# A transformer layer on one core: the attention's loop written out, and the second norms kept in place

**Profile.** One profiled execution on the slowest core, in us unless ns is written; L12 is line 12 of the kernel. 1 busy time (PEld: TensorE's weight loads), 2 busy tenths in 40 slices (PEclk: granted clock), 3 DMA queues, 4 the chain that ended last, 5 costly groups with the idle time before them and its releaser, 6 DMA issues. The chain is left out here.

```text
span 523.2 us, 12524 instructions
## 1 busy us (share of the span) xinstructions
PE 478.3 (91%) x3679; PEld 371.1 (71%) x3679; DVE 375.2 (72%) x919; ACT 298.0 (57%) x738; POOL 350.0 (67%) x581
## 2 busy tenths in 40 slices
PE   3589999999999999989999699588999999999994
PEld 2336777776677677766777466346999999999663
DVE  5388688878878878877888878426766568767446
ACT  2115668767767776876787458432555555555310
POOL 5695887778587867857766504777777277157671
PEclk9659999999999999999999889969999999999998
DMA  5431154313222312524321100113444355344532
GB/s 153 113 89 46 37 165 138 87 51 92 54 59 77 90 36 60 184 75 133 88 61 39 30 0 24 43 45 102 124 135 130 110 145 146 96 142 123 151 91 76
DMA packets 55144, 47.62 MB, mean 91 GB/s; under 512 B 7600, under 2 KB 49712, under 8 KB 55088
## 3 DMA queue, kind: packets, MB, share of 16 engines
q1 hardware_dynamic: 50992, 38.53, 26.5%
q0 software_dynamic: 4096, 8.40, 5.4%
HBM read 16.35 MB, written 17.43 MB: 65 GB/s over the span
## 5 line engine op out<-in xcount | busy, mean ns | idle before, releaser
L834 DVE TENSOR_REDUCE MX<-ps 128x2 f32<-128x512 f32 x256 | 169.6, 687 | 51.3 <-PE ps L1117 48.4
L544 ACT ACTIVATE PR<-ps 128x512 f32<-128x512 f32 x256 | 146.8, 597 | 71.1 <-PE ps L1134 69.8
L1117 PE MATMUL ps<-KZ,QK 96*128 96x512 f32 x256 | 119.9, 475 | 12.6 <-DVE MX L834 7.5
L1134 PE MATMUL ps<-QK,KZ 104*128 104x256 f32 x512 | 114.6, 308 | 4.1 <-DMA QK<-MT 2.5
L1134 PEld LDWEIGHTS ps<-QK,KZ 104*128 104x128 f32 x512 | 89.9, 191 | 36.7 <-issue 17.3
L1380 PE MATMUL ps<-tok,VX 128*128 128x128 f32 x680 | 90.1, 276 | 2.1 <-DVE VX L1027 1.9
L408 POOL DMA_INDIRECT PR<-ys,SLOT x64 | 63.0, 984 | 42.6 <-DMA ys<-late 22.5
L439 POOL TENSOR_SCALAR KZ<-QK,cst 128x256 fp32r<-128x256 f32 x192 | 88.6, 477 | 0.0
L1380 PEld LDWEIGHTS ps<-tok,VX 128*128 128x128 f32 x680 | 82.6, 192 | 2.9 <-DVE VX L1027 2.8
L391 POOL DMA_INDIRECT xs<-XN,SLOT x64 | 62.8, 981 | 19.6 <-issue 19.6
L1117 PEld LDWEIGHTS ps<-KZ,QK 96*128 96x128 f32 x256 | 51.0, 200 | 30.2 <-DVE MX L834 13.4
(11 more groups left out here) (125 smaller groups left out, 632.0 us busy)
## 6 DMA issues: line engine op xcount, KB each, us to landing
QK<-HL SPq DMA_DIRECT2D x192, 64.0 KB, 2.0
HL<-xs SPq DMA_DIRECT2D x27, 192.0 KB
ys<-late SPq DMA_DIRECT2D x27, 192.0 KB
xs<-XF SPq DMA_DIRECT2D x8, 512.0 KB, 3.7
up_raw<-in_w_up SPq DMA_DIRECT2D x9, 256.0 KB, 2.8
out<-X SPq DMA_DIRECT2D x8, 256.0 KB, 2.7
xs<-XF SPq DMA_DIRECT2D x3, 448.0 KB, 3.4
dn_raw<-in_w_down SPq DMA_DIRECT2D x9, 128.0 KB, 2.6
```

Source lines behind the costliest of these rows:

```text
L544: act.activation(PR[:, h % 8, :, :], ps[:, SB + (pb + h) % 3, :].rearrange("p (a t) -> p a t", a=TT), ACT.Exp, scale=SCALE).then_inc(ex_ok, 1)
L834: dve.tensor_reduce(MX[:, qt, 2 * hp:2 * hp + 2], ps[:, SA + u % 2, :].rearrange("p (h k) -> p h k", h=2), op=ALU.max, axis=AX.X).then_inc ...
L1117: mm(ps[:, SA + u % 2, :], QK[0:KA, pa, 0, g, qt * P:(qt + 1) * P], KZ[0:KA, pa, g, j:j + 2, :], start=True, stop=True).then_inc(sa_ok, 1)
L1134: last = mm(ps[:, SB + (pb + h) % 3, kt * S:(kt + 1) * S], KZ[0:KB, pb, g, j, kt * P:(kt + 1) * P], QK[0:KB, pb, 0, g, :], start=True, sto ...
```

**Starting point.**

- median of 3 runs: 525.69 us (525.08 to 526.97)
- profiled execution, its own time: 525.02 us
- its span in the trace: 523.2 us
- mean granted TensorE clock: 0.957
- TensorE busy (PE): 478.3 us, 91%
- VectorE busy (DVE): 375.2 us, 72%
- GpSimd busy (POOL): 350.0 us, 67%
- ScalarE busy (ACT): 298.0 us, 57%
- instructions: 12524

**Task.**

```python
B, S, d = 16, 256, 128              # batches, tokens, width; 16 heads of 8
n = layernorm(x)
q, k, v = (n @ W + b for each of Wq, Wk, Wv), split into heads; q, k = rope(q), rope(k)
x = x + softmax(q @ k.T / sqrt(8)) @ v @ Wo + bo

xf = layernorm(x)                   # the second norm
gates = sigmoid(xf @ Wg)            # 8 experts, two of them for each token
w = the two largest gates of a token, divided by their sum
shared = silu(xf @ Ws1) * (xf @ Ws3) @ Ws2
routed = sum over the two: w * (silu(xf @ We1[e]) * (xf @ We3[e]) @ We2[e])
out = x + (shared + routed) / 3
```

**Patch.** All iterations from -2 to 17 are now written out by a Python loop, so every wait and every offset is a constant. ScalarE writes the second norm of every batch straight into `XN2` and its transpose into `XF`; `keep_tokens`, the buffers `xn2` and `xf`, the semaphore `keep_ok` and all waits on it are gone, and `tok` shrinks from 7 to 3 tiles of 128 columns. TensorE reads `XN2` and `XF` in place of the small buffers. Where code asked whether `i` is an integer, the question is dropped.

```diff
-        tok = sb("tok", [P, 7 * P])
+        tok = sb("tok", [P, 3 * P])
...
-        xn2 = tok[:, 2 * P:4 * P].rearrange("p (a d) -> p a d", a=TT)
-        xf = tok[:, 4 * P:6 * P]
...
-        def run(eng, iteration):
-
-            first = NBUF
-            turns = 2
-            for i in range(-2, first):
-                iteration(i, i % NBUF, stages(i), i)
-            with eng.Fori(first, first + (turns - 1) * NBUF + 1, NBUF) as base:
-                for r in range(NBUF):
-                    iteration(base + r, (first + r) % NBUF, (True,) * 5, first)
-            for i in range(first + turns * NBUF, NB + 2):
-                iteration(i, i % NBUF, stages(i), i)
+        def run(iteration):
+
+            for i in range(-2, NB + 2):
+                iteration(i, i % NBUF, stages(i))
...
             def scatter_ready(g):
 
                 pool.wait_ge(slot_ok, g + 1)
-                pool.wait_ge(keep_ok, min(KEPT, sum(GB[:g + 1])))
...
-            def keep_tokens(t):
-
-                pool.wait_ge(xf_ok, t + 1)
-                pool.tensor_copy(XF[:, bass.ds(t * S, S)], xf)
-                pool.tensor_copy(XN2[:, tiles(t), :], xn2).then_inc(keep_ok, 1)
...
-                if dyn or 3 <= i < KEPT + 3:
-                    keep_tokens(i - 3)
...
                 def second_norm():
                     t = i - 2
-                    kept = isinstance(i, int) and t >= KEPT
                     act.wait_ge(xt2_ok, t + 1)
-                    if kept and t == NB * 3 // 4:
+                    if t == NB * 3 // 4:
                         act.wait_ge(zero_st, 16 * len(ZERO_PARTS))
-                    if not kept and (not isinstance(i, int) or t >= 1):
-                        act.wait_ge(keep_ok, t)
-                    act.activation(XF[:, t * S:(t + 1) * S] if kept else xf, ps[:, PM + 1, 0:S], ACT.Copy).then_inc(xf_ok, 1)
+                    act.activation(XF[:, t * S:(t + 1) * S], ps[:, PM + 1, 0:S], ACT.Copy).then_inc(xf_ok, 1)
...
                 def second_apply():
                     t = i - 2
-                    kept = isinstance(i, int) and t >= KEPT
-                    if not kept and (not isinstance(i, int) or t >= 1):
-                        act.wait_ge(xt2_ok, t)
-                        act.wait_ge(keep_ok, t)
-                    norm_apply(t, X[:, tiles(t), :], XN2[:, tiles(t), :] if kept else xn2, rstd2, nbias2, rs2, xn2_ok)
+                    norm_apply(t, X[:, tiles(t), :], XN2[:, tiles(t), :], rstd2, nbias2, rs2, xn2_ok)
```

More of the change, by code:

```diff
@@ L195, in layer_kernel @@
         x2_ok = sem("x2_ok")
-        xt2_ok = sem("xt2_ok"); xf_ok = sem("xf_ok"); keep_ok = sem("keep_ok")
+        xt2_ok = sem("xt2_ok"); xf_ok = sem("xf_ok");
         g_ok = sem("g_ok")
@@ L243, in layer_kernel @@
         ROUTE_AT = {NB - 2: 0, NB - 1: 1}
-        KEPT = NBUF * 3 - 2
         ROUTE_BANK = (PM, SA)
         def tiles(b):
-            return bass.ds(b * TT, TT)
+            return slice(b * TT, b * TT + TT)
         def stages(i):
             return (0 <= i + 2 < NB, 0 <= i + 1 < NB, 0 <= i < NB, 0 <= i - 1 < NB, 0 <= i - 2 < NB)
-        def run(eng, iteration):
-            first = NBUF
-            turns = 2
-            for i in range(-2, first):
-                iteration(i, i % NBUF, stages(i), i)
-            with eng.Fori(first, first + (turns - 1) * NBUF + 1, NBUF) as base:
-                for r in range(NBUF):
-                    iteration(base + r, (first + r) % NBUF, (True,) * 5, first)
-            for i in range(first + turns * NBUF, NB + 2):
-                iteration(i, i % NBUF, stages(i), i)
+        def run(iteration):
+            for i in range(-2, NB + 2):
+                iteration(i, i % NBUF, stages(i))
         block = ctx.enter_context(nc.Block())
@@ L283, in _, with iteration @@
             load_tokens(2)
-            def iteration(i, ph, has, _):
+            def iteration(i, ph, has):
                 front, _, scores, _, _ = has
@@ L309, in iteration @@
                             stack(g, r)
-                if isinstance(i, int) and i == -2:
+                if i == -2:
                     load_tokens(3)
-                if isinstance(i, int) and i in ZERO_AT:
+                if i in ZERO_AT:
                     sp.wait_ge(zeros_ok, 1)
@@ L315, in iteration @@
                         sp.dma_start(xz_v[g][:, lo * D:hi * D], ZEROS[:, 0:(hi - lo) * D]).then_inc(zero_st, 16)
-                if not isinstance(i, int) or NBUF <= i < NBUF + NEX:
+                if NBUF <= i < NBUF + NEX:
                     e = bass.ds(i - NBUF, 1)
@@ L319, in iteration @@
                     sp.dma_start(dn_raw[:, e, :, :], w_down[:, e, :, :]).then_inc(wld, 16)
-            run(sp, iteration)
+            run(iteration)
             def tiles_through(k):
@@ L413, in add_bias @@
             def add_bias(f):
-                if isinstance(f, int) and f == 0:
+                if f == 0:
                     pool.wait_ge(bb_ok, 1)
@@ L441, in pad_keys, with iteration @@
                 last.then_inc(kz_ok, 1)
-            def keep_tokens(t):
-                pool.wait_ge(xf_ok, t + 1)
-                pool.tensor_copy(XF[:, bass.ds(t * S, S)], xf)
-                pool.tensor_copy(XN2[:, tiles(t), :], xn2).then_inc(keep_ok, 1)
-            def iteration(i, ph, has, _):
+            def iteration(i, ph, has):
                 front, _, _, _, gates = has
-                dyn = not isinstance(i, int)
                 if gates:
-                    if dyn or i >= 3:
+                    if i >= 3:
                         pool.wait_ge(xn2_ok, i - 2)
                     root(i - 2, mv2, rstd2, nbias2, mvs2, rr2, rs2)
-                if dyn or -1 <= i < NB - 3:
+                if -1 <= i < NB - 3:
                     pool.wait_ge(xn_ok, i + 3)
                     first_root(i + 3)
-                if not dyn and i == -2:
+                if i == -2:
                     pool.wait_ge(xn_ok, 1)
@@ L462, in iteration @@
                 f, pf = i + 2, (ph + 2) % NBUF
-                if front and (dyn or i != -1):
+                if front and (i != -1):
                     rotate(f)
                     low_part(f)
-                if front and (dyn or i != -2):
+                if front and (i != -2):
                     add_bias(f)
-                if not dyn and i == -2:
+                if i == -2:
                     rotate(1)
-                if dyn or 3 <= i < KEPT + 3:
-                    keep_tokens(i - 3)
-                if not dyn and NB - 1 <= i <= NB:
+                if NB - 1 <= i <= NB:
                     if i == NB - 1:
@@ L479, in iteration @@
                         pad_keys(f, pf, g)
-                        if not dyn and i == -2 and g == 1:
+                        if i == -2 and g == 1:
                             low_part(1)
-                if not dyn and i == -2:
+                if i == -2:
                     add_bias(f)
-                if not dyn and i == 0:
+                if i == 0:
                     pool.memset(ZEROS, 0.0).then_inc(zeros_ok, 1)
-            run(pool, iteration)
+            run(iteration)
             for n in range(12, 2 * GT[0]):
@@ L514, in evac_heads @@
                 act.wait_ge(pv_ok, b * G + 2 * half + 2)
-                if half == 0 and (not isinstance(b, int) or b >= 1):
+                if half == 0 and (b >= 1):
                     act.wait_ge(un_ok, b * TT)
@@ L526, in iteration @@
                     act.wait_ge(xt_ok, f + 1)
-                    if not isinstance(i, int) or f >= 1:
+                    if f >= 1:
                         act.wait_ge(v_ok, f)
@@ L532, in maxima_evac @@
                     act.wait_ge(mt_ok, i + 1)
-                    if not isinstance(i, int) or i >= 1:
+                    if i >= 1:
                         for g in range(G):
@@ L541, in exp_head @@
                     act.wait_ge(sb_ok, n + 1)
-                    if h % G == 0 and (not isinstance(b, int) or n >= 8):
+                    if h % G == 0 and (n >= 8):
                         act.wait_ge(pv_ok, b * G + h // G - 1)
@@ L557, in second_norm @@
                     t = i - 2
-                    kept = isinstance(i, int) and t >= KEPT
                     act.wait_ge(xt2_ok, t + 1)
-                    if kept and t == NB * 3 // 4:
+                    if t == NB * 3 // 4:
                         act.wait_ge(zero_st, 16 * len(ZERO_PARTS))
-                    if not kept and (not isinstance(i, int) or t >= 1):
-                        act.wait_ge(keep_ok, t)
-                    act.activation(XF[:, t * S:(t + 1) * S] if kept else xf, ps[:, PM + 1, 0:S], ACT.Copy).then_inc(xf_ok, 1)
+                    act.activation(XF[:, t * S:(t + 1) * S], ps[:, PM + 1, 0:S], ACT.Copy).then_inc(xf_ok, 1)
                 def values_evac():
                     f, pf = i + 2, (ph + 2) % NBUF
-                    if isinstance(i, int) and f == 0:
+                    if f == 0:
                         act.wait_ge(setup_pool, 2)
```

(66 more changed lines are left out.)

**Outcome.** The kernel now needs 1.1% less time.

| | before | after |
|---|---|---|
| median, this pair of measurements | 525.38 us (523.75 to 526.97, 4 runs) | 518.96 us (518.2 to 521.41, 4 runs) |
| profiled execution: its time, its span | 525.02 us, 523.2 us | 518.45 us, 516.6 us |
| mean granted TensorE clock | 0.957 | 0.962 |
| TensorE busy | 478.3 us | 474.9 us |
| GpSimd busy | 350.0 us | 344.3 us |

The kernel is faster: 525.38 - 518.96 = 6.4 us, a ratio of 0.9886 with a 95% interval of 0.984 to 0.9932.

A forecast was written before the change was run, and what follows sets the result against it. The prediction took TensorE to bound attention and the feed-forward behind it. Between 2.6 us (waits) and 3.2 us (distances) would come back, not added together: 525.7 - 2.7 = 523.0 us, range 521.4 to 525.0.

The forecast's parts named there:

- TensorE sets the pace in the attention, so what an iteration loses is lost to the end: Attention stage: TensorE works with hardly a gap, feed-forward is on TensorE too, so lost time stays lost; no separate size.
- ScalarE's idle time ahead of the second norm and the two waits of TensorE behind it are one delay handed on: Attention loop: ScalarE's 0.71 us idle passes to TensorE's score matmul and output projection, 2.6 us together in six iterations.
- GpSimd's copies are worth nothing by themselves: Attention loop: saving GpSimd's copies gains nothing by itself, as TensorE does not wait for GpSimd.
- The sum by the waits: TensorE's waits for ScalarE in six loop iterations: 1.1 us at a score matmul, 1.5 us at the output projection, 2.6 us.
- The sum by the distances: Between transposes of the maxima: loop iterations take 18.59 us, the last mostly written-out one 18.06; 0.53 us more, 3.2 in six.
- The back edge and the register waits are worth nothing: Attention loop: the back edge shows no gap of its own on TensorE, so nothing was counted for it.
- Fetching three more iterations of code could stall TensorE: Straight-line attention code: fetches stall TensorE 0.7 us in each of six iterations, giving 527.3 us; called unlikely, slower overall 8%.

**Why the prediction was right in its direction and wrong in its size.**

The prediction gave 523.0 us, 2.7 us less than before; the kernel took 518.96 us, 6.4 us less. The main cause is the handover, not the loop. In the loop iterations the second norm of a batch went into one small buffer, and ScalarE could not overwrite it before GpSimd had copied the previous batch out. It stood idle for 0.7 us, and TensorE then waited twice for jobs that came late behind it, which cost it 0.86 us in the iteration read closely. On the mean of the six the distance fell from 18.59 to 17.68 us with the change, 5.5 us together. With the loop and all copies kept and three small buffers taken in turn, the kernel took 519.82 us, against 524.8 us before. With the loop written out and the single buffer kept it took 523.76 us.

| kernel | time | mean distance from one iteration to the next, 3 to 9 |
|---|---|---|
| before: loop, one small buffer | 524.8 us | 18.59 us |
| written out, one small buffer | 523.76 us | 18.32 us |
| loop, three small buffers, same copies | 519.82 us | 17.76 us |
| the change, with the wide `tok` | 520.06 us | 17.70 us |

Point by point:

- **TensorE sets the pace in the attention, so what an iteration loses is lost to the end.** Right. The six iterations gave back 5.5 us, and the span became 6.6 us shorter; behind the last full iteration only 0.4 us were given back.
- **ScalarE's idle time ahead of the second norm and the two waits of TensorE behind it are one delay handed on.** Right. With three buffers the idle time and both waits vanish together. The prediction left open whether the norm waited for GpSimd's copies or for register work; it was the copies. In all six iterations of the loop the norm started 0.17 to 0.19 us after the end of the second copy (137.66 us and 137.83 us in one), and it still waited for it in the kernel without a register in its waits. The profile called this wait "issue".
- **GpSimd's copies are worth nothing by themselves.** Right as to their work: with every copy still made and three buffers, the distance was 17.76 us, against 17.68 to 17.70 us without copies and without the loop. What counted was when they ended, as ScalarE waited for them.
- **The sum by the waits: 2.6 us in six iterations.** This is the step that failed, by its size. The waits' idle times, 0.17 and 0.25 us, were taken as what an iteration loses, but between the same three starts TensorE took 1.33 us before and 0.47 us after, so the loss was 0.86 us. An idle time on PE runs from the modelled end of the matmul before, and in an undisturbed stream the next matmul starts ahead of that end: 0.24 us after a start, where the length is given as 0.40 us. This overlap is lost at each wait, and the idle time doesn't count it: 0.16 us at the first and 0.17 us at the second. The remaining 0.11 us lie in the score product itself, whose second half started 0.23 us after its first in place of 0.12 us. Over six iterations 0.86 us make 5.2 us in place of 2.6 us. The Trainium skill (TensorE: Matmul & The Clock Gate, Step-by-step: what each phase is for) has a stream of matmuls hide the drain of one behind the filling by the next, which an isolated one can't; by that rule a wait costs the drain beside the idle time. The trace agrees in direction: the two waits cost 0.44 us beside their 0.42 us of idle time.
- **The sum by the distances: 18.59 - 18.06 = 0.53 us an iteration, 3.2 us.** Too small as well, as the yardstick was a disturbed iteration. The distance of 18.06 us holds one score product that is 0.4 us late, at 76.56 us. The matmul's row shows no wait, but that of its weight load does, 0.51 us for the transfer of the maxima rows into QK (`DMA QK<-MT`). The same iteration of the changed kernel, 17.67 us long, does not have this wait. The first written-out distance behind the loop, from 201.56 to 219.26 us, was 17.70 us in the kernel before, and would have given 0.89 us an iteration and 5.3 us in all.
- **The back edge and the register waits are worth nothing.** Nearly right. Writing the loop out alone brought 0.27 us an iteration, 1.7 us in six, and a time of 523.76 us against 524.8 us, a ratio of 0.9984 whose interval reaches over 1; after the wait was gone the loop was worth only 17.76 - 17.70 = 0.06 us. The two parts overlap: without registers the copy ended 0.19 us sooner after the transposes of the maxima and the norm followed it 0.09 us faster, and once nobody waits this is worth little.
- **Fetching three more iterations of code could stall TensorE**, which the prediction named as the strongest way to a slower kernel and held unlikely. It did not: 17.68 us an iteration is even from 89 to 213 us. The traffic of the two instruction queues rose from 0.70 to 0.76 MB. Between 142 and 200 us, mostly the second turn of the loop, they moved nothing before, and 7 packets after the change. The Trainium skill (Runtime: NRT & Kernel Launch, Instruction fetch mechanics) has a taken branch that leaves the fetched window stall on a fetch, and straight code stream on its own. Straight code did so here. With the loop kept and the wait gone, the first distance of each turn (from iteration 3 to 4 and from 6 to 7) was 17.81 and 17.83 us. The others were 17.73 to 17.74 us, among them the one from 5 to 6, in which TensorE itself goes back, so a turn cost less than 0.1 us.

Two things stay open. In the distance from iteration 11 to 12 both kernels with a loop took 18.24 us and the three without took 17.68 to 17.70 us, although that iteration is written out in all of them. The difference arises at one score product that waits for the transfer of the maxima rows, and only in the two with a loop; why the transfer came late there is not shown. The row of the kernel before:

```profile
243.64 0.50 PE L1134 MATMUL ps<-QK,KZ 104*128 104x256 f32 x2 [0.28 <-DMA QK<-MT]
```

And the gains outside the six iterations, 1.1 us in the profiled pair, are of the size by which the profiled executions differ at their start (the first transposes of the maxima came at 35.69 us in the changed kernel and at 36.85 to 37.17 us in the other four), so they are not claimed for the change.

**What to carry to other kernels.**

When the engine that sets the pace waits in the middle of a dense stream of matmuls, price the wait by the starts of the same instructions in an iteration without it, not by the idle time shown for the matmuls: here that was 0.42 us for a loss of 0.86 us. The idle time of the weight loads that wait for the same releasers, 0.96 us, was nearer; other weight loads stood idle in both kernels where nothing was lost, so their idle time as a whole is no price. Take as yardstick several undisturbed iterations, not the nearest one. An engine that is not the bottleneck can still hold a small buffer: where another engine's copy frees it, more buffers taken in turn give nearly the same gain as writing in place and dropping the copies, 5.0 of 5.5 us here.

**What the runs showed that was not expected.**

- The profile gave "issue" as releaser for a wait on a semaphore that GpSimd raises, in all six iterations of the loop (4.2 us), although the copy that raised it is in the trace; it had ended 0.17 to 0.19 us earlier. With the loop written out and the single buffer kept it had ended 0.08 to 0.09 us earlier in five iterations and 0.36 us earlier in one, and that longer lag is not explained. "Issue" is not yet proof that an engine was busy with its own instruction stream.
- The hardware loop, with all waits and offsets from registers on five engines, cost 0.06 us an iteration of 17.7 us where nothing else waited, and 0.27 us where it lay ahead of a wait.
- ScalarE's idle time understates its loss as well. It showed 0.69 us ahead of the norm, but from the start of the exponentials to that of the norm 0.84 us were lost, and TensorE lost 0.86 us behind it: the delay was handed on at about its full length.
